# Reading both PSUM banks of a score pair with one VectorE instruction in an attention kernel

**Profile.** The page is one execution under the profiler, slowest core; times in us unless marked ns, Lnnn a source line. Parts: engine busy times, 40 slices in busy tenths (PEclk is TensorE's granted clock), DMA queues, the critical chain, the costliest instruction groups (busy, mean ns, idle before and its releaser), DMA issues.

```text
span 1756.7 us, 56221 instructions
## 1 busy us (share of the span) xinstructions
PE 1591.9 (91%) x23504; PEld 916.4 (52%) x23504; DVE 1147.4 (65%) x2678; ACT 1058.5 (60%) x1953; POOL 520.0 (30%) x411
## 2 busy tenths in 40 slices
PE   4798888896899999999999999999999999999987
PEld 2223333333555665565557565655765575566545
DVE  5766666644576677667766676776667667766744
ACT  2678887773455656655565556465645655564654
POOL 1000000003334324524252343244243423432331
PEclk8889999998799999999999999999999999999999
DMA  3443333333565466545645654565456546545641
GB/s 87 132 153 106 111 109 109 104 126 105 163 213 157 128 177 202 149 123 168 205 125 156 207 160 144 161 208 154 113 177 197 141 132 216 170 140 150 193 126 30
DMA packets 235362, 260.26 MB, mean 148 GB/s; under 512 B 111976, under 2 KB 183272, under 8 KB 234984
## 3 DMA queue, kind: packets, MB, share of 16 engines
q1 hardware_dynamic: 229736, 255.51, 48.2%
q10 hardware_dynamic: 5376, 1.18, 0.4%
HBM read 130.52 MB, written 92.54 MB: 127 GB/s over the span
## 4 chain that ended last, share of the span: by engine, by line
PE 56%; ACT 10%; DVE 5%; issue 2%; DMA 1%; POOL 0%; SPq 0%; DVEq 0%; ACTq 0%; POOLq 0%
PE p_up L1519 16%; PE p_gap L1455 7%; PE p_gap L1434 6%; PE p_down L1498 6%; PE p_gap L1418 5%; PE p_gap L1473 5%; ACT hid L1247 4%; ACT pr L1236 3%; ACT L1247 3%; PE p_gap L1485 3%; PE p_gap L1530 2%; PE p_up L1473 2%; PE p_up L1434 2%; DVE std L1269 1%; DVE pT L1326 1%
## 5 line engine op out<-in xcount | busy, mean ns | idle before, releaser
L1247 ACT ACTIVATE hid<-p_up,cols 128x160 f32<-128x160 f32 (+31 forms) x512 | 330.6, 697 | 469.7 <-PE p_up L1519 468.9
L1203 POOL TENSOR_TENSOR pr<-xa,ker_mask 128x32 f32<-128x32 f32 (+31 forms) x256 | 332.4, 1315 | 492.3 <-DMA xa<-s_scratch 381.8
L420 ACT ACTIVATE e_hid<-p_hid,b1c 128x1024 f32<-128x1024 f32 x256 | 268.7, 1112 | 85.6 <-PE p_hid L718 84.7
L1236 ACT ACTIVATE pr<-pr,nmx 128x80 f32<-128x80 f32 (+31 forms) x512 | 256.3, 502 | 37.8 <-DVE nmx L1351 36.5
L1326 DVE COPY pT<-p_gap 128x512 f32<-128x512 f32 x298 | 201.1, 687 | 92.2 <-PE p_gap L1455 89.1
L1351 DVE CUSTOM_DVE_ANT_0 pr<-p_down,pr 128x80 f32<-128x80 f32 (+31 forms) x512 | 200.1, 428 | 77.9 <-PE p_down L1498 72.8
L1519 PE MATMUL p_up<-ker_rows,w_up 32*64 32x16 f32 (+31 forms) x4096 | 182.8, 411 | 38.1 <-ACT hid L1247 32.6
L1455 PE MATMUL p_gap<-a_ident,pr 128*128 128x128 f32 x1192 | 188.5, 288 | 9.6 <-ACT pr L1236 2.6
L1269 DVE TENSOR_SCALAR std<-p_gap 128x512 f32<-128x512 f32 (+1 forms) x242 | 145.0, 640 | 64.0 <-PE p_gap L1434 61.8
L1455 PEld LDWEIGHTS p_gap<-a_ident,pr 128*128 128x128 f32 x1192 | 133.0, 144 | 88.5 <-issue 38.1
L1498 PE MATMUL p_down<-hid,w_down 64*32 64x16 f32 (+31 forms) x4096 | 174.5, 398 | 1.3 <-DVE nmx L1351 1.0
(11 more groups left out here) (136 smaller groups left out, 1897.7 us busy)
## 6 DMA issues: line engine op xcount, KB each, us to landing
s_scratch<-std SPq DMA_DIRECT2D x112, 512.0 KB, 3.7
gs<-gT_scratch SPq DMA_DIRECT2D x128, 256.0 KB
rot<-raw_sin SPq DMA_DIRECT2D x256, 128.0 KB, 2.9
s_scratch<-std SPq DMA_DIRECT2D x64, 384.0 KB, 2.5
rsb<-r_scratch SPq DMA_DIRECT2D x128, 128.0 KB, 3.2
xa<-s_scratch SPq DMA_DIRECT2D x8, 512.0 KB, 5.4
xa<-s_scratch SPq DMA_DIRECT2D x8, 496.0 KB, 5.3
xa<-s_scratch SPq DMA_DIRECT2D x8, 480.0 KB, 5.6
```

What stands on the lines that cost most here:

```text
L420: nc.scalar.activation(hid[:, j % AB], p_hid[:, j % HB], ACT.Gelu, bias=b1c[:, ep:ep + 1])\
L1203: nc.gpsimd.tensor_tensor(pr[:, 2 * s:2 * s + 2, w], xa[:, s % RING, :, wx], ker_mask[:, :, wx], ALU.add)\
L1236: nc.scalar.activation(pr[:, t, keys(ib, t)], pr[:, t, keys(ib, t)], ACT.Exp, scale=-1.0, bias=nmx[:, t:t + 1], accum_out=sums[:, t:t + 1] ...
L1247: nc.scalar.activation(hid[:, t // 2 % 2, two, 0:n_keys], p_up[:, two, 0:n_keys], ACT.Gelu, bias=cols[:, 3:4]).then_inc(gelu_done, 1)
```

**Starting point.**

- median of 3 executions: 1753.19 us (1751.28 to 1757.93)
- the profiled execution, its own time: 1758.45 us
- its span in the profile: 1756.7 us
- mean granted TensorE clock: 0.967
- busy: TensorE matmul / VectorE / ScalarE / GpSimd: 1591.9 (91%) / 1147.4 (65%) / 1058.5 (60%) / 520.0 us (30%)
- chain that ended last, by engine: TensorE 56%, ScalarE 10%, VectorE 5%, issue 2%, DMA 1%
- of it, line 1434 (score matmuls into `p_gap`): 6%
- of it, line 1269 (the reads that are changed): 1%
- TensorE's `up` waiting for the gelu, whole run: 32.6 us in 51 waits

**Reference program.**

```python
q, k, v = heads(x @ w_qkv);  q, k = rope(q), rope(k)
scores = einsum("bhid,bhjd->bhij", q, k) / sqrt(64)
kerple = -p * log1p(a * |i - j|)
hdn = gelu(concat([scores, kerple], heads) @ w1 + b1)      # 32 -> 32
scores = scores + kerple + (hdn @ w2 + b2)                 # 32 -> 16
weights = softmax(where(causal, scores, -inf))
out = (weights @ v) @ w_o
```

**Modification.** A bank's record gets a field `two`: for a bank at an even place (even place of `p_gap`, even bank of `p_up`) a view of it and its right neighbour, else `None`. Where the first bank of a score pair has such a view, VectorE waits for both banks, reads them with one instruction and then counts both as read. Otherwise, where a pair begins in the second place of `p_gap`, the two instructions stay.

```diff
-        Bank = namedtuple("Bank", "ps fill read full empty free_sem free")
+        Bank = namedtuple("Bank", "ps fill read full empty free_sem free two")
 ...
         def gap_bank(key):
             k = used["gap"]
             used["gap"] = k + 1
-            banks[key] = Bank(p_gap[:, k % GAPS, :], gap_fill, gap_read, k + 1, k + 1 + GAPS, gap_read, k + 1)
+            banks[key] = Bank(p_gap[:, k % GAPS, :], gap_fill, gap_read, k + 1, k + 1 + GAPS, gap_read, k + 1,
+                              None if k % GAPS else p_gap[:])
 
         def side_bank(key, bank, gelus):
             k = used["side"]
             used["side"] = k + 1
-            banks[key] = Bank(p_up[:, bank, :], side_fill, side_read, k + 1, k + 1, gelu_done, gelus + bank // 2 + 1)
+            banks[key] = Bank(p_up[:, bank, :], side_fill, side_read, k + 1, k + 1, gelu_done, gelus + bank // 2 + 1,
+                              None if bank % 2 else p_up[:, bank:bank + 2, :])
 ...
                 if not isinstance(used, int) or used:
                     dve.wait_ge(s_stored[slot], used)
+                if two[0].two is not None:
+                    dve.wait_ge(two[1].fill, two[1].full)
+                    nc.vector.tensor_scalar(
+                        std[:, slot, 0:2 * heads * n].rearrange("p (i r n) -> p r i n", r=2, n=n),
+                        two[0].two[:, :, 0:heads * n].rearrange("p r (i n) -> p r i n", n=n), HD ** -0.5,
+                        None, ALU.mult).then_inc(two[1].read, 2)
+                    return
                 for r in range(2):
                     dve.wait_ge(two[r].fill, two[r].full)
                     nc.vector.tensor_scalar(
```

**After the run.** New time over old: 1.006, so slower.

| | before | after |
|---|---|---|
| median of 6 executions | 1754.43 us (1751.28 to 1757.93) | 1764.05 us (1762.36 to 1766.28) |
| ratio | 1 | 1.006, 95% interval 1.0044 to 1.0076 |
| profiled execution: own time / span | 1758.45 / 1756.7 us | 1764.91 / 1763.1 us |
| VectorE instructions in the profile | 2678 | 2532 |

The changed kernel is slower by 9.6 us, 0.6%. The forecast was 1.7 us faster, in a range up to 1758 us.

A forecast was written before the change was run, and what follows sets the result against it. TensorE, busy 91% of the span, was taken to set the pace. A gain of 1 to 2 us from shorter reads and zero for the late first bank gave 1751.5 us, 1.7 below the median before, range 1744 to 1758.

The forecast's parts named there:

- little of VectorE's saving lies on the path: Score-pair reads on VectorE: of some 12 us saved, only 1 to 2 us was taken to shorten the kernel.
- merging saves 12 us of VectorE's busy time: 146 merged score-pair reads: each saves an instruction cost of 0.08 us, some 12 us of VectorE's busy time.
- waiting for both banks costs nothing: Full-width score blocks: a pair's banks are filled together, so waiting adds nothing and both are free 0.08 us sooner.
- the late first bank counts as zero: Close score fillers: first bank free after 1.21 instead of 0.68 us; the 0.6 us head start lost costs zero.
- The way to a slower kernel that was named: About 60 close successions per run each lose 0.26 us or more, giving 1765 us; slower by over 0.5%: chance 0.10.
- The sum: Whole kernel: 1 to 2 us gained from earlier free banks, zero for the late first bank, giving 1751.5 us.

The follow-up runs named there:

- the late start alone: Against the kernel before: 146 even pairs read by two instructions, each freeing its own bank, the first waiting until both banks are filled; 1755.94 us against 1754.97, ratio 1.0005.

**Why the prediction was wrong.**

The main cause of the slowdown is that one instruction for two banks gives the first bank free together with the second. TensorE, which sets the pace and works in order, takes that first bank up again soon after, at 33 places for a filler that needs no other bank. Merging the reads at these 33 places alone made the kernel slower by 0.42% (interval 0.27 to 0.58). With two instructions as before and only the first release moved to the end of the second, the kernel was slower by 0.41% (interval 0.26 to 0.56), against 0.60% for the change.

- **That little of VectorE's saving lies on the path: right, as far as the noise lets one see.** Merging only the 55 pairs in `p_up`, where nothing takes the first bank alone, gave 0.9998 of the time before (interval 0.9979 to 1.0018).
- **That merging saves 12 us of VectorE's busy time: nearly.** It was 8.5 us over 146 pairs, 0.06 us each and not 0.08. The Trainium skill, in "VectorE: DVE Perf Modes", section "The TRN2 errata", prices a read from PSUM at 120 cycles and one per column at 0.96 GHz: an estimate by that is 0.66 us for 512 columns and 1.19 us for 1024. The traces agree within 4% (0.68 and 1.22 us). But two reads with no wait between them took 1.29 us together and not twice 0.68, so 0.07 us was hidden already and merging saved only another 0.07.
- **That waiting for both banks costs nothing, from a block of wide scores: nearly right.** With the late start alone the time was 1.0005 of before, interval 0.9990 to 1.0021. But in step 0 of the second query block, where three pairs follow each other, it alone lost 0.21 us, and on top of the late release it counts too: in step 3 of that block the late release alone lost 0.15 us and the change, which has both, 0.42.
- **That the late first bank counts as zero, since "the filler ends with its second bank, which comes free no later": this step failed.** It looked only at a score pair that follows a score pair. At 33 places the next filler is a transpose, a projection or the sums and takes the first bank alone, so the second bank's time has no bearing on it. Merging these 33 pairs alone cost 0.42%, 7.8 us. For a pair behind a pair the reason held at the place that the prediction looked at, the start of the third query block: the second pair was filled 3.53 us after the step's first gelu before and 3.54 after. Only VectorE's read of it came later, 2.59 us after the last one where it had been 1.98, and merging the 58 such pairs alone cost 0.18% (interval 0.03 to 0.33).
- **The way to a slower kernel that was named: right that the early first bank counts, close in size by luck.** It said about 60 close successions of score pairs at 0.26 us or more, and 1765 us; measured were 1764.05 us. But 60 times 0.26 us is 15.6 us and not the 12 that lead to 1765, and such successions gave only 2.9 us; the 33 one-bank fillers, which it didn't name, gave 7.8. It had one chance in ten. The plan of the kernel, which lists every filler in order, would have shown the transposes behind the pairs, so it deserved far more.

The sum also took one block for all. The third block's steps of 3 us have 1.3 to 1.4 us of `up` between a pair and the next filler (1333.00 to 1334.34 in the trace before). In step 1 of the second block `up` has 160 keys and takes 0.8 us, so the filler behind it is there before a read of 0.96 us is over. At the place that the prediction did look at, the step stayed at 10.0 us, because TensorE finished the second pair at the same moment and only VectorE, which had idle time, ran 0.6 us late.

The Trainium skill, in "PSUM — Partial Sum Buffer", section "PSUM bank collisions raise a hardware error", says to guard PSUM by bank and 32-partition quadrant, with by bank as the simple version. One semaphore step for two banks is still safe, but it is coarser than that rule asks; the run with the late release shows what the coarser guard alone costs here, 0.41%.

What stays open: the steps that repeat in every batch account for 7.3 of the 10.1 us by which the two profiled executions differ. The rest shows as single steps that are 1 to 3 us longer in one batch of one execution. The largest, 3.1 us, has a late load and a granted clock of 0.51 for 3.4 us in it; no run isolated whether the change brings these about. It is also open what in the 58 pairs behind pairs costs the 0.18%, as a late start alone lengthened the same step as much.

**What to carry to other kernels.**

Before joining two reads of a double buffer into one, ask for each place who takes the first buffer next, whether it needs the other one too, and how much work it has ahead of that; an instruction's cost saved on an engine with slack (here 8.5 us) buys nothing, while a buffer given back some 0.4 us late to the engine that sets the pace cost 0.2 to 0.4 us in each of three steps of a batch. Join reads where the consumer waits for the last buffer in any case (here the 55 pairs in `p_up`), and expect little but fewer instructions. If the consumer takes both buffers, look at when its second one is done: the first one's head start can be worth nothing. Price a latency in the stage with the shortest steps, not in the one with the widest tiles.

**What the runs showed of the hardware.**

A VectorE read across two neighbouring PSUM banks took 1.22 us for 1024 columns and 0.95 to 0.96 us for 768, against 1.29 and 1.02 us for two back-to-back instructions of half the width. From 768 to 1024 columns the read grew by 0.27 us, from 384 to 512 by 0.13 us, the same per column, so no extra cost for crossing a bank shows. A second instruction that needn't wait adds only 0.06 to 0.07 us beyond its columns.

The matmuls of one score pair, four records in the trace and with 64 rows each, took 1.72 us where the banks came free one after the other and 1.13 us where both were free at the start.
